# The first ctx block projected for four groups of heads in the opening, x turned into the scores' banks, and three half units a turn late in the loop

## What was changed

The keys of the second group of heads (heads 8 to 15, "h" = 1 below) for context block 0 are projected in the opening, together with those of the first group, k slice by k slice: four banks in place of two. Visit ("keys", 1, 0) leaves the loop, so 59 visits, 236 parts, are left there, and every later part stands four places earlier. Turns 0 to 52 take four parts each as before, turns 53 to 60 three, turns 61 to 63 none. The fourth bank of the opening is bank 0 of the scores' banks, and x is transposed into the scores' banks 1, 2, 3, 0 in place of the projections' banks. The queries' projection, which writes the same four banks, therefore waits ahead of its first matmul for the last low part of x; before, that wait stood ahead of the second third of its matmuls. ScalarE copies four key banks in place of two ahead of the copies of x.

```diff
@@ -50,12 +50,12 @@
 STAGES = QUADS // 2
 HALF = D // 2
 PARTS_OF_VISIT = 4
-PARTS = (4, 4, 4, 4)
+FULL_TURNS, FULL_PARTS, LATE_PARTS = 53, 4, 3
 VISITS = [("keys", 0, c) for c in range(CHUNKS)]
 for h_ in range(STAGES):
     VISITS += [("values", h_, c) for c in reversed(range(CHUNKS))]
     if h_ + 1 < STAGES:
-        VISITS += [("keys", h_ + 1, c) for c in range(CHUNKS)]
+        VISITS += [("keys", h_ + 1, c) for c in range(CHUNKS) if (h_, c) != (0, 0)]
 PIECE = 1024
 TERNARY = [(mat, k, 2, 0, D) for mat in MATS[0:4] for k in range(0, DT, 2)]
 TERNARY += [("gate", k, 1, lo, min(PIECE, 2 * INNER - lo)) for k in range(DT) for lo in range(0, 2 * INNER, PIECE)]
@@ -253,6 +253,9 @@
         ctx_high = events("ctx_high", FRESH[1:])
         ctx_low_v, ctx_low_g = events("ctx_low_v", FRESH[1:CHUNKS]), events("ctx_low_g", FRESH[CHUNKS:])
         key_order = [(h, c, m) for h in range(STAGES) for c in range(CHUNKS) for m in range(2)]
+        key_order.remove((1, 0, 0))
+        key_order.remove((1, 0, 1))
+        key_order[2:2] = [(1, 0, 0), (1, 0, 1)]
         value_order = [(h, c, pair) for h in range(STAGES) for c in reversed(range(CHUNKS)) for pair in range(2)]
         keys_projected, keys_copied = events("keys_projected", key_order), events("keys_copied", key_order)
         values_projected, values_copied = (events("values_projected", value_order),
@@ -288,14 +291,18 @@
 
         def visit_done(i):
 
-            kind, h, c = VISITS[i]
+            kind, h, c = VISITS[i] if i else ("keys", 1, 0)
             return (keys_projected if kind == "keys" else values_projected).at(h, c, 1)
 
         def parts_of(s):
 
-            first = sum(PARTS) * (s // BLOCKS) + sum(PARTS[:s % BLOCKS])
-            parts = [divmod(CHUNKS * PARTS_OF_VISIT + p, PARTS_OF_VISIT) for p in range(first, first + PARTS[s % BLOCKS])]
+            first, end = (FULL_PARTS * min(t, FULL_TURNS) + LATE_PARTS * max(0, t - FULL_TURNS) for t in (s, s + 1))
+            parts = [divmod(CHUNKS * PARTS_OF_VISIT + p, PARTS_OF_VISIT) for p in range(first, end)]
             return [(i, r) for i, r in parts if i < len(VISITS)]
+
+        def key_bank(h, c, m):
+            use = ("keys", h, c, m)
+            return work.of[use] if use in work.of else scores.of[use]
 
         def highs_after(i, r):
 
@@ -376,6 +383,8 @@
                 for _ in range(WARMING):
                     pe.matmul(psum[:, 0, 0:P], ident[:, :], ident[:, :], start=True, stop=True)
                 banks = [work.take(("keys", 0, 0, m), keys_copied.at(0, 0, m))[0] for m in range(2)]
+                banks += [work.take(("keys", 1, 0, 0), keys_copied.at(1, 0, 0))[0], 0]
+                scores.hold(0, ("keys", 1, 0, 1), keys_copied.at(1, 0, 1))
                 high = lambda k, m: wk_hi[:, k, m * P:(m + 1) * P]
                 low = lambda k, m: wk_lo[:, k, m * P:(m + 1) * P]
                 for k in range(DT):
@@ -391,11 +400,12 @@
                     for m, w in enumerate(banks):
                         mm = pe.matmul(psum[:, w, :], high(k, m), cl, start=False, stop=(k == DT - 1))
                         if k == DT - 1:
-                            mm.then_inc(*keys_projected.made(0, 0, m))
+                            mm.then_inc(*keys_projected.made(m // 2, 0, m % 2))
 
             def turn_x():
                 for t in range(B):
-                    w, free = work.take(("x", t), parts_split.at("x", t))
+                    w = (t + 1) % QUAD
+                    free = scores.hold(w, ("x", t), parts_split.at("x", t))
                     pe.wait_ge(*row_normed.at(0, t))
                     if free:
                         pe.wait_ge(*free)
@@ -405,13 +415,12 @@
 
             def project_queries():
                 pe.wait_ge(*slice_high.at("wq"))
-                pe.wait_ge(*x_copied.at(B - 1))
+                pe.wait_ge(*parts_split.at("x", B - 1))
                 for g in range(DT):
                     scores.hold(g, ("q", g), q_scaled.at(g))
                     for k in range(DT):
                         pe.matmul(psum[:, g, :], wq_hi[:, k, g * P:(g + 1) * P], xh_hi[:, k, :], start=(k == 0),
                                   stop=False)
-                pe.wait_ge(*parts_split.at("x", B - 1))
                 for g in range(DT):
                     for k in range(DT):
                         pe.matmul(psum[:, g, :], wq_hi[:, k, g * P:(g + 1) * P], xh_lo[:, k, :], start=False,
@@ -541,7 +550,7 @@
                     dve.wait_ge(*x_copied.at(t))
                     columns = slice(t * P, (t + 1) * P)
                     dve.tensor_tensor(xh_lo[:, :, columns],
-                                      psum[:, work.of["x", t], :].rearrange("p (k t) -> p k t", k=DT),
+                                      psum[:, scores.of["x", t], :].rearrange("p (k t) -> p k t", k=DT),
                                       xh_hi[:, :, columns].bitcast(F32),
                                       ALU.subtract).then_inc(*parts_split.made("x", t))
 
@@ -687,7 +696,7 @@
                 if h >= 2 and (c, m) == (0, 0):
                     act.wait_ge(*scored.at(BLOCKS * 2 * (h - 1) - 1, QUAD - 1))
                 act.wait_ge(*keys_projected.at(h, c, m))
-                act.copy(kT(h, m)[:, c * CHUNK:(c + 1) * CHUNK], psum[:, work.of["keys", h, c, m], :]).then_inc(
+                act.copy(kT(h, m)[:, c * CHUNK:(c + 1) * CHUNK], psum[:, key_bank(h, c, m), :]).then_inc(
                     *keys_copied.made(h, c, m))
 
             def copy_values(h, c, pair):
@@ -709,7 +718,7 @@
                 for t in range(B):
                     act.wait_ge(*x_turned.at(t))
                     act.copy(xh_hi[:, :, t * P:(t + 1) * P],
-                             psum[:, work.of["x", t], :].rearrange("p (k t) -> p k t", k=DT)).then_inc(
+                             psum[:, scores.of["x", t], :].rearrange("p (k t) -> p k t", k=DT)).then_inc(
                                  *x_copied.made(t))
 
             def turn_bias():
@@ -745,8 +754,9 @@
                 act.wait_ge(*slice_in[k].at("ctx"))
                 act.copy(wk_hi[:, k, :], wk_sb[:, k, :]).then_inc(*slice_high.made("wk", k))
             high_of_ctx(1)
-            copy_unit(0, 1)
-            copy_unit(0, 3)
+            for h in range(2):
+                for m in range(2):
+                    copy_keys(h, 0, m)
             copy_rows()
             act.wait_ge(*wq_in.at("all"))
             act.copy(wq_hi[:, :, :], wq_sb[:, :, :]).then_inc(*slice_high.made("wq"))
```

## The program it belongs to

```python
x = x + _L0_xattn_ref(_layernorm(x, axis=-1), ctx_1024, bias, Wq, Wk, Wv, Wo)
...
q = _split_heads(query_antecedent @ Wq, h) * d_head ** (-0.5)
k = _split_heads(memory_antecedent @ Wk, h)
v = _split_heads(memory_antecedent @ Wv, h)
logits = jnp.einsum('bhqd,bhkd->bhqk', q, k) + bias
weights = jax.nn.softmax(logits, axis=-1)
x = jnp.einsum('bhqk,bhkd->bhqd', weights, v)
```

## The kernel as it stood

| | before |
|---|---|
| median of 3 runs | 983.29 us (980.52 to 991.42) |
| profiled execution, time | 979.04 us |
| profiled execution, span | 976.6 us |
| TensorE matmul busy | 911.2 us (93%) |
| VectorE busy | 623.5 us (64%) |
| ScalarE busy | 502.1 us (51%) |
| GpSimd busy | 215.2 us (22%) |
| mean granted TensorE clock | 0.97 |
| chain that ended last: TensorE / VectorE / GpSimd | 79% / 9% / 5% |
| first score matmul (turn 0) starts | 52.30 us |
| turn 60 starts | 562.79 us |
| turns 61, 62, 63 start | 575.72, 580.14, 585.35 us |

### Its profile

How to read it: one execution, slowest core, us unless ns; L and a number is a source line. 1 busy time by engine, 2 the same in 40 slices (tenths; PEclk the granted TensorE clock), 3 DMA queues, 4 the chain that set the end, 5 groups by cost and what they waited for, 6 DMA issues and landing times.

```text
span 976.6 us, 22422 instructions
## 1 busy us (share of the span) xinstructions
PE 911.2 (93%) x9506; PEld 750.4 (77%) x9506; DVE 623.5 (64%) x1256; ACT 502.1 (51%) x988; POOL 215.2 (22%) x216
## 2 busy tenths in 40 slices
PE   7999999999988999989999957878999999999996
PEld 5888786886866887877887833644799999999995
DVE  6379987786786678677677666775651112566551
ACT  3545666565684566675457534688410102455551
POOL 2010135011063011151101102688110201111100
PEclk8999999999998999999999978999899999999999
DMA  9435374213352113451140471000099947899930
GB/s 331 142 131 171 121 255 166 93 66 131 109 193 77 48 61 104 156 177 43 58 133 34 129 283 69 6 1 12 34 370 386 371 159 265 287 380 345 340 86 14
DMA packets 76173, 154.73 MB, mean 158 GB/s; under 512 B 5416, under 2 KB 9000, under 8 KB 75552
## 3 DMA queue, kind: packets, MB, share of 16 engines
q1 hardware_dynamic: 73952, 148.40, 43.7%
q0 software_dynamic: 2112, 4.80, 2.1%
HBM read 140.24 MB, written 11.90 MB: 156 GB/s over the span
## 4 chain that ended last, share of the span: by engine, by line
PE 79%; DVE 9%; POOL 5%; issue 3%; DMA 3%; SPq 0%; ACT 0%; POOLq 0%; DVEq 0%; ACTq 0%
PE psum L2031 12%; PE psum L438 7%; PE psum L340 6%; PE psum L461 6%; PE psum L361 6%; PE psum L2046 6%; PE psum L342 6%; PE psum L341 6%; PE psum L362 5%; PE psum L363 5%; DVE prob L565 3%; PE psum L2063 2%; PE psum L2065 2%; PE psum L2064 2%; DVE probT L574 1%
## 5 line engine op out<-in xcount | busy, mean ns | idle before, releaser
L731 ACT ACTIVATE prob<-prob,shift 128x512 f32<-128x512 f32 x256 | 181.8, 712 | 88.9 <-DVE shift L586 88.9
L565 DVE CUSTOM_DVE_ANT_0 prob<-psum,biasmap 128x512 f32<-128x512 f32 x256 | 161.7, 686 | 67.6 <-PE psum L438 67.3
L799 POOL TENSOR_TENSOR ctx_part<-ctx_raw,ctx_part 128x2048 fp32r<-128x2048 f32 x24 | 111.1, 4630 | 423.0 <-ACT ctx_part L684 423.0
L361 PE MATMUL psum<-wv_hi,ctx_part 128*128 128x256 f32 x512 | 150.7, 294 | 0.0
L574 DVE STREAM_TRANSPOSE probT<-prob 128x2048 f32<-128x2048 f32 x64 | 147.4, 2303 | 0.7 <-ACT prob L731 0.5
L362 PE MATMUL psum<-wv_lo,ctx_part 128*128 128x256 f32 x512 | 144.8, 283 | 0.8 <-issue 0.8
L363 PE MATMUL psum<-wv_hi,ctx_part 128*128 128x256 f32 x512 | 144.6, 282 | 0.0
L2031 PE MATMUL psum<-xT,wring 128*128 128x128 f32 (+3 forms) x1024 | 134.0, 291 | 0.4 <-ACT xT L2385 0.4
L2031 PEld LDWEIGHTS psum<-xT,wring 128*128 128x128 f32 x1024 | 130.4, 191 | 1.8 <-ACT xT L2385 0.7
L361 PEld LDWEIGHTS psum<-wv_hi,ctx_part 128*128 128x128 f32 x512 | 97.8, 191 | 26.8 <-issue 26.0
L340 PE MATMUL psum<-ctx_part,wk_hi 128*128 128x512 f32 x248 | 104.8, 423 | 0.4 <-issue 0.4
(11 more groups left out here) (258 smaller groups left out, 1429.0 us busy)
## 6 DMA issues: line engine op xcount, KB each, us to landing
wring<-in_w SPq DMA_DIRECT2D x64, 1024.0 KB, 8.1
ctx_raw<-in_ctx_t SPq DMA_DIRECT2D x27, 1024.0 KB, 5.2
raw_piece<-in_w_gate_t SPq DMA_DIRECT2D x16, 512.0 KB, 4.1
ternary_weights<-ternary_piece SPq DMA_DIRECT2D x21, 256.0 KB, 2.2
raw_piece<-in_w_down_t SPq DMA_DIRECT2D x10, 512.0 KB, 5.0
raw_piece<-in_w_gate_t SPq DMA_DIRECT2D x8, 384.0 KB, 4.0
ternary<-ternary_weights SPq DMA_DIRECT2D x1, 2816.0 KB, 9.5
raw_piece<-in_w_i_t SPq DMA_DIRECT2D x4, 512.0 KB, 5.4
```

The source lines that it names most:

```text
L361: pe.matmul(place, keys_of(0, k), wv_hi[:, k, columns], start=(k == 0), stop=False)
L565: dve.tensor_tensor_reduce(places_of(s)[:, j, :], psum[:, j, :], biasmap[:, (s % BLOCKS) * BANK:(s % BLOCKS + 1) * BANK], 1.0, HIGHEST, AL ...
L731: exp = act.activation(places_of(s)[:, j, :], places_of(s)[:, j, :], ACT.Exp, bias=shift[:, s % 2, j:j + 1], scale=-1.0, accum_out=sums[:, ...
```

## Expected

The prediction took TensorE to bound the kernel in both opening and loop. Its terms, 9.4 + 2 + 2.5 = 13.9 us, less some 1.5, gave about 12.5 us saved: 970.5 us, range 963 to 979.

## On the chip

The changed kernel takes 960.06 us (median of 4 executions, 955.11 to 962.78), the kernel before, over all its executions up to then, 985.49 us (980.52 to 991.42).

The account below looks back on a forecast made before the run.

Parts of the forecast that it names:

- The opening: Before the loop: 5.4 us of added matmuls fill TensorE's 3.50 us idle and keep the clock up; 2.5 us gained.
- the terms written down, 3.5 and 4 less 5.4: Before the loop: 3.50 us idle for x filled, half-clock busy time shrinking by about 4 us, against 5.4 us added work.
- The late turns: Turns 53 to 60, three parts each: 9.4 us from turns 53 to 59 and 2 us from turn 60's multiplication.
- three-part turns: Turns 53 to 59 each lose one part of 1.35 us, TensorE still above VectorE's 5.3 us a turn: 9.4 us gained.
- turn 60: Its three parts, 4.1 us, fit into existing waits; the clock stays up, multiplication falls from 5.83 to nearer 4: 2 us gained.
- less 1.5: Deduction of some 1.5 us for turns in which VectorE's score, bias, transpose chain outlasts three parts.

## Review

### Why the prediction was right in its direction and wrong in its size

The forecast was 12.5 us less, to 970.5 (from 983.3 the terms give 970.8); measured were 25 us less (985.5 to 960.1). In what follows a part is a quarter of the projection of one block of context rows, 1.35 us of matmuls; a turn is the scores and weights of 32 tokens, and each fourth turn also multiplies a quad (one batch entry, four heads) by its values; a visit is four parts.

**The opening: right in mechanism.** The forecast was that the added 5.4 us of matmuls would fill the 3.50 us in which TensorE waited for x, keep the clock at 2.4 GHz instead of 1.2, and gain 2.5 us net (of which the terms written down, 3.5 and 4 less 5.4, make 2.1). In the traced pair the granted clock from 17 to 27.5 us went from 0.51 to 1.00, and the first score started at 48.69 us instead of 52.30: 3.6 us. How fully it holds varies: a second kernel with the same opening had 0.84 there and started at 50.40, a third started at 48.30, and those with the old opening at 51.5 to 52.3.

**The late turns: right in mechanism, too large in size.** The forecast was 9.4 us from three-part turns and 2 from turn 60, less 1.5. Turns 53 to 59 gained 7.7 us (54.98 to 47.31), about 1 us of it because a stall went from turn 57. VectorE was counted at 5.3 us a turn and was busy for 41.5 of the 47.3 us, 5.9 a turn of 6.8, and TensorE waited 2.9 us for it there, where before it waited for nothing from VectorE. The granted clock stayed at 1.00 all the same. Turn 60 lost 0.9 us where 2 were to be gained: its multiplication did keep full clock (3.70 us, not 5.83; granted clock over the turn 1.00, not 0.74), but it began later, and TensorE then stood for 2.66 us on instructions while the next stage's weights were being loaded. That stop comes with parts in turn 60: the three kernels that have them show 2.3 to 2.7 us of it, the others at most 0.64. With only the late turns changed the kernel took 982.7 us, a ratio of 0.9975 (0.9926 to 1.0024); with the new opening and no three-part turns at all 957.0 us.

**The step that failed: the sum had no term for turns 0 to 52,** and gave no reason for leaving them out. In the traced pair its own terms came to 10.4 us (opening and turns 53 to 60), near the 12.5 forecast, and turns 0 to 52 to 9.3 us more. Moving four parts out of the loop lets every later visit end one turn earlier against the quads, and with it the issue of the context load that waits for the visit: of 14 loads that were issued 7.1 us or more into a multiplying turn, 13 are now issued at its start. **The main cause of the measured outcome is this shift.** With the shift alone, the old opening kept and the moved projection left out of the computation, the kernel took 969.9 us against 984.4 (ratio 0.9818, 0.9731 to 0.9905); of its 14.5 us some 3 come from the turn that it leaves without parts.

**What the shift removed** is shown: TensorE used to stop for 1.2 to 1.9 us inside a score, in turns 13, 21 and 49, and for 0.5 in turn 41, without any wait on an engine. The stops make 5.3 us, and those four turns were 9.9 us longer than in the changed kernel; with GpSimd's long subtraction split in both kernels, which takes another stall out of both, the four made 15.7 of the 16.1 us that turns 0 to 52 gave. The stops came back at the same instructions when only the late turns were changed. They were gone with the shift alone, and also when the context loads alone were held back by some 5 us with TensorE's instructions untouched, though there the later loads brought other stalls and the whole took 992.9 us. So 1024 KB of context moving at the time when TensorE runs through 160 small matmuls and a score held up the transfer of its next instructions: the block that turn 49 stopped for began 0.58 us behind the start of the turn, with the loads held back 2.22 us ahead of it, with the shift alone 2.74 us ahead. In turn 21 the granted clock over the 4 us behind the gap was 0.58, most of it the lower level of 1.2 GHz, so 1.9 us of standing cost about 4. The Trainium skill, in "Runtime: NRT & Kernel Launch", section "Instruction fetch mechanics", says that instructions come in blocks of 16 KiB over a DMA queue of the engine's own and that crossing a block is "mostly hidden". The trace agrees in the block (77 packets, 1.26 MB, in the instruction queue, 16 KB each); it agrees with "mostly hidden" for most crossings, also behind nine of the 14 late loads, where it cost less than 0.4 us, and not at the stops, where one cost up to 1.9 us in the loop, and 2.66 us in turn 60.

**What the shift did not remove** is the other stall, in turns 28 and 44: an instruction of VectorE that meets GpSimd's 4.6 us subtraction waits for its end (4.87 us in place of 0.56, 3.69 in place of 0.17). Splitting the subtraction in quarters brought these turns to 11.7 to 12.5 us from 12.9 to 19.6, 8.8 us of median for the kernel before and 12.5 us for the changed one. The Trainium skill says in "SBUF — State Buffer", section "Who interferes with whom", that VectorE and GpSimd share a pair of ports as an exclusive lock for a whole instruction, which a VectorE instruction needs when it has two SBUF inputs or runs in a two-port mode, and not when it has at most one SBUF input outside those modes. The traces agree for the masked extremes (two SBUF inputs), which stretch, and for the bias addition, which reads one operand from PSUM and stays at 0.68 us; the weight pieces stretch too, with one input, and the traces do not show their mode. Whether such a turn takes 12 or 20 us hung on which of two starts less than 1 us apart came first (weights 0.2 us ahead of the subtraction: 12.2 us; 0.5 us behind it: 19.5 us): one trace of the shifted kernels had both turns short, one had turn 44 long, one had both long.

**What stays open.** The new opening with four parts a turn is 13 us faster than the shift alone, and its opening ended only 1.7 us earlier in the traces. The collisions of turns 28 and 44 (15.5 us between these two traces) would cover the rest, but whether the old opening makes them likelier, or four executions were unlucky, was not settled. With GpSimd's subtraction in quarters in both kernels, where these collisions are gone, the gain was 29 us and the opening's share in the traces 3.5, which speaks against a large hidden part of the opening. Nor do the runs give the shift's part of the 25 us closely: by its interval, the shift alone is worth 9 to 26 us. Why five of the 14 late loads led to a stop of 0.4 us or more and nine did not was not worked out either, beyond that a block of instructions has to be needed just then.

### What to carry to other kernels

Moving work out of a long loop moves the phase of everything that is released by it: list the transfers and the other engines' long instructions that hang on the moved events, and look at what they will then run beside, before the sum is called complete. In a trace, compare the lengths of like turns; a turn that is 2 to 8 us longer than its kind is a stall that a change of phase can remove or make, and it deserves a term in the forecast or in its range. Where VectorE and GpSimd both work on SBUF, short GpSimd instructions bound what a collision can cost: with instructions of 1.3 us in place of 4.6, no held VectorE instruction took more than 1.9 us, where some had taken 5.

### What the runs showed of the hardware that was not expected

- An engine can run out of instructions: gaps of up to 2.7 us on TensorE without a semaphore to wait for, in the attention the long ones (1.2 us and more) all in or right behind the 160 small matmuls of a multiplied quad. In turn 60 of the changed kernel it cost 2.66 us with the DMA engines full (q1 at 111% of 16 engines' time from 552.5 to 556 us).
- The next 16 KB block of TensorE's instructions is fetched about one block ahead: at the median some 240 of its 256 instructions were still to run when the transfer began. The transfer took about 1 us, and behind a stop TensorE went on 1.3 to 1.6 us after it had landed.
- Busy time of VectorE can be waiting: 16 us more in the changed kernel (623.5 to 639.4) for the same 1,256 instructions, since the time that an instruction is held by GpSimd is counted as busy. Six weight pieces of 128x1024 took 3.5 to 5.0 us in place of 0.73, which none did before. Their own turns (16, 20, 24, 36, 40, 52) kept their length, but the turns behind them (17, 21, 25, 37, 41, 53) were 0.3 to 0.9 us longer than with GpSimd's subtraction split in quarters.
